# Latent attention: 35 more unused matmuls among the first projections, spreads and score tiles

## The chip, the cores and the metric

The kernel runs on all 8 cores of one Trainium2 chip. Its time is the device time of the slowest core, in microseconds, so an edit counts only as far as it moves the end of that core. Core 1 was the slowest in the profiled execution, and all rows below are of core 1.

## The reference

Four sublayers follow each other on a stream of 1024 tokens per batch entry and 512 features, each with a layer norm ahead and a residual sum behind: gated linear attention, a feed-forward with 4-bit weights, latent attention, and a sparse feed-forward. The change touches the third:

```python
q_latent = x @ wq_d
kv_latent = x @ wkv_d
q = (q_latent @ wq_u).reshape(b, s, HEADS, HALF)
k = (kv_latent @ wk_u).reshape(b, s, HEADS, HALF)
v = (kv_latent @ wv_u).reshape(b, s, HEADS, HEAD_DIM)
q = q * cos + _rotate_half(q) * sin
k = k * cos + _rotate_half(k) * sin
attn = softmax(einsum('bqhd,bkhd->bhqk', q, k) * scale)
out = einsum('bqhk,bkhd->bqhd', attn, v).reshape(b, s, d) @ wo
```

Here x is the normed stream, there are 16 heads, each latent has 64 features, a head has 16 rotated features for queries and keys and 32 for values.

## The kernel before

In latent attention each core computes the keys and values of all tokens that it attends to and the queries of its own 256 tokens. TensorE's program is written out by hand. First the normed rows are turned (`turn`), then two blocks of latents are made (`latents`). After that a list called `FIRST` gives the order of the pieces, one letter each:

- `("p", n)` is `project(n)`: six matmuls (two outputs, each as three products of high and low halves, L74 to L76), with 64 rows of weights. Units 1 and 4 are queries, 256 columns; the others are keys, 512 columns.
- `("s", m)` is `spread(m)` (L2722): four matmuls with 32 rows, which place the rotated heads in pairs.
- `("a", i)` is `query_scores(i)` (L2733): two matmuls with 64 rows each on different halves of the rows. VectorE takes their maximum (`maximum`, L2575).
- `("v", i)` is `value(i)`: three matmuls with 64 rows into `sums[i % 2]`, copied out by ScalarE (`copy_values`, L2420).
- `("top", q)` turns the maxima of a quad (L2740) once VectorE has joined them (`join_top`, L2581).

Behind `FIRST` come 32 steps with key scores (`key_scores`, L2751), whose exponentials ScalarE takes (L2496), and from the fourth step on the products of probabilities and values (`weigh_values`, L2769 and L2774), with 128 rows.

Projections, spreads, scores and tops share three buffers, `ring`, in turn: `wait_ring` makes each piece wait until the reader of the piece three places ahead is done. For a projection that reader is VectorE's table product (`multiply`, L2560); for a spread ScalarE's copy (L2437 or L2440); for a score tile VectorE's maximum. A rotated unit goes `multiply` on VectorE, an addition on GpSimd (L2397), a rounding on ScalarE (`high_rotated`, L2425) and a difference on VectorE (`low_rotated`, L2565); only then can its spreads be made. VectorE's queue is in a fixed order: the table products, `low_rotated` 0 to 2, then the maxima, with `low_rotated(3)` behind the first, `multiply(4)` behind the fourth, `low_rotated(4)` behind the fifth, `multiply(5)` behind the sixth, `low_rotated(5)` behind the seventh, and `join_top(0)` behind the eighth.

`keep_warm(count)` issues `count` matmuls of 128x128 weights on 512 columns of finished weights into `sums[1]` (L2661). Nothing reads their result. They carry no semaphore.

Of the kernel before, what the change touches and what calls it, by code (L numbers as in the profile page):

```python
# [2232 lines left out]
def latent_attention(nc, stream, ident, norm, own_norm, latent, sparse, cos_sin, own_cos_sin, x_own, region,  # L2233
# [10 lines left out]
    with Scope(nc, "att") as s:  # L2244
# [79 lines left out]
        def b_tile(i):  # L2324
# [6 lines left out]
                 ("a", 3), ("p", 4), ("a", 4), ("v", 1), ("a", 5), ("p", 5), ("a", 6), ("s", 3), ("v", 2), ("a", 7), ("s", 4),  # L2331
                 ("v", 3), ("a", 8), ("top", 0), ("s", 5), ("v", 4), ("a", 9), ("v", 5), ("a", 10), ("v", 6), ("a", 11),
                 ("v", 7)]
        SPREAD_AFTER = {12: 6, 13: 7, 14: 8, 17: 9, 19: 10, 21: 11}
        STEPS1 = []
        for i in range(B_TILES):
# [3 lines left out]
            if (LEAD + i) % 8 == 1 and LEAD + i <= A_TILES + 1:  # L2340
                STEPS1[i].append(("top", (LEAD + i) // 8 - 1))
            if LEAD + i in SPREAD_AFTER:
                STEPS1[i].append(("s", SPREAD_AFTER[LEAD + i]))
        ORDER1 = [tile for tile in FIRST if tile[0] != "v"] + [tile for step in STEPS1 for tile in step]
        PLACE = {tile: n for n, tile in enumerate(ORDER1)}

        def ring_of(kind, i):
            return ring[PLACE[kind, i] % len(ring)]
# [59 lines left out]
        def _(act):  # L2408
# [23 lines left out]
            def copy_spread(m):  # L2432
                kind, quad, half = SPREADS[m]
                pairs = slice(2 * quad, 2 * quad + 2)
                act.wait_ge(spread_done, m + 1)
                if kind == "k":
                    act.activation(k_pairs[:, pairs, half * TB:(half + 1) * TB], ring_of("s", m)[:], ACT.Identity,  # L2437
                                   bias=latent.unit_row).then_inc(spread_copied, 1)
                else:
                    act.copy(q_pairs[:, pairs, :], ring_of("s", m)[:, :, 0:OWN]).then_inc(spread_copied, 1)  # L2440
# [43 lines left out]
            for i in range(B_TILES):  # L2484
# [11 lines left out]
                act.activation(probs[i % SLOTS], ring_of("b", i)[:], ACT.Exp).then_inc(exp_done, 1)  # L2496
                if LEAD + i in SPREAD_AFTER:
                    copy_spread(SPREAD_AFTER[LEAD + i])
                if i == 8 * 2:
# [157 lines left out]
        def _(pe):  # L2657
            def keep_warm(count):

                for _ in range(count):  # L2660
                    pe.matmul(sums[1][:], latent.hi[:, 0:P], latent.hi[:, 0:TB], start=True, stop=True)  # L2661
# [137 lines left out]
            step = {"p": project, "s": spread, "v": value, "a": query_scores, "b": key_scores, "top": turn_top}  # L2799
            for kind, i in FIRST:  # L2800
                step[kind](i)
                if (kind, i) in (("p", 0), ("p", 2)):
                    keep_warm(6 if i == 0 else 4)
            for n, tiles in enumerate(STEPS1):
                for kind, i in tiles:
                    step[kind](i)
# [270 lines left out]
def latent_sublayers(nc, stream, ident, token_norm, latent, cos_sin, own_cos_sin, w_sparse, out, stored):  # L3077

    with Scope(nc, "la") as keep:
        x_own = keep.sb("x_own", [P, OWN_TILES, DIM])  # L3080
        region = keep.sb("region", [P, 6 * 2 * TB])
        att_hi, att_lo = (keep.sb(x, [P, QUADS, OWN], F32R) for x in ("att_hi", "att_lo"))
        halves = keep.sb("halves", [P, 2 * WIDE], F32R)
        wo_hi, wo_lo = halves[:, 0:WIDE], halves[:, WIDE:2 * WIDE]
        own_norm = Norm(keep, OWN_TILES)
        sparse = SparseInputs(keep, stream, latent, w_sparse)
        o_hi_done, o_lo_done, own_done = keep.sem("o_hi_done"), keep.sem("o_lo_done"), keep.sem("own_done")
        latent_attention(nc, stream, ident, token_norm, own_norm, latent, sparse, cos_sin, own_cos_sin, x_own, region,
                         att_hi, att_lo, halves, wo_hi, wo_lo, o_hi_done, o_lo_done, own_done)
        sparse_feed_forward(nc, ident, own_norm, latent, sparse, x_own, region, att_hi, att_lo, halves, out, stored)  # L3090
# [124 lines left out]
```

## Time and profile before

| what | us |
|---|---|
| median of three runs | 1087.94 |
| lowest and highest of the three | 1059.5 and 1120.98 |
| profiled execution | 1059.69 |
| span of its slowest core (1) | 1057.8 |
| span of its fastest core (6) | 1046.7 |
| TensorE busy in the span | 979.9 |
| VectorE busy in the span | 701.7 |
| ScalarE busy in the span | 350.8 |

Times in the rows are microseconds from the start of the span of core 1. The granted clock (PEclk) is the part of TensorE's full 2.4 GHz that it was given: 1.00 or, at 1.2 GHz, 0.50; a value between is a mean over the stretch. A matmul's duration in the timeline is from start to end and overlaps with the next one's; what counts in a row of them is the distance from start to start.

### The profile page before, as it was taken

What the parts mean: (1) busy time and instruction counts of PE and PEld (TensorE: products, weight loads), DVE (VectorE), ACT (ScalarE), POOL (GpSimd) and SP (SyncE); (2) the same over time, 40 slices, a digit from 0 to 9 for tenths busy, and PEclk for the clock granted to TensorE, in tenths of its full rate; (3) what the DMA queues carried; (4) which work ended last, traced back from release to release, by engine and by line L of the source; (5) the groups of instructions that cost most, each with busy time, mean ns of one, the idle gap of its engine ahead of it and who ended that gap; (6) DMA issues with size and microseconds to landing.
All of it is one profiled execution on the core that took longest, in us unless ns stands there. A gap on an engine that the chain in (4) does not pass through costs nothing. (4 is left out here: it accounts for less than half of the span.)

```text
span 1057.8 us, 13713 instructions; the slowest of 8 cores (1046.7 to 1057.8 us)
## 1 busy us (share of the span) xinstructions
PE 979.9 (93%) x5379; PEld 798.4 (75%) x5379; DVE 701.7 (66%) x1087; ACT 350.8 (33%) x553; POOL 117.4 (11%) x217
## 2 busy tenths in 40 slices
PE   4996778887998999999999999999999998999998
PEld 3885467767886888888888888888888875555997
DVE  5587737765785876656766666766665477566776
ACT  2565514422231222221222212222122233567542
POOL 0001148673011000000000000000000003200000
PEclk9998889999999999999999999999999996599999
DMA  5155530314106412222012221122000021202510
GB/s 163 31 130 141 129 76 1 66 21 111 26 21 164 121 33 60 60 60 56 19 47 60 60 60 34 28 59 60 1 1 1 1 81 49 81 2 82 190 50 21
DMA packets 51713, 64.93 MB, mean 61 GB/s; under 512 B 24800, under 2 KB 38976, under 8 KB 49984
## 3 DMA queue, kind: packets, MB, share of 16 engines
q1 hardware_dynamic: 46432, 63.12, 21.7%
q10 hardware_dynamic: 5216, 0.92, 0.5%
q8 instruction: 43, 0.70, 0.3%
q14 instruction: 22, 0.18, 0.1%
HBM read 57.00 MB, written 7.01 MB: 61 GB/s over the span
## 5 line engine op out<-in xcount | busy, mean ns | idle before, releaser
L316 DVE TENSOR_TENSOR fp_hidden<-fp_gelu,fp_up 128x512 f32<-128x512 f32 x64 | 43.8, 686 | 122.8 <-PE fp_up L76 122.8
L365 ACT ACTIVATE fp_gelu<-fp_gate 128x512 f32<-128x512 f32 x64 | 38.2, 598 | 248.8 <-PE fp_gate L76 248.8
L294 DVE TENSOR_TENSOR k_stream<-k_stream,fp_down 128x512 f32<-128x512 f32 x128 | 87.3, 686 | 42.0 <-PE fp_down L76 40.3
L371 ACT CAST fp_h_hi<-fp_hidden 128x512 fp32r<-128x512 f32 x64 | 39.6, 618 | 86.4 <-DVE fp_hidden L316 86.4
L121 POOL TENSOR_TENSOR k_rstd<-k_var,k_power 128x4 f32<-128x4 f32 x4 | 4.0, 1008 | 558.4 <-DVE k_var L115 558.4
L74 PE MATMUL fp_up<-f_feats,f_first_hi 128*128 128x512 f32 x128 | 50.7, 396 | 3.3 <-DVE fp_hidden L316 3.3
L2575 DVE TENSOR_REDUCE att_half_top<-att_ring 128x2 f32<-128x1024 f32 x32 | 38.9, 1223 | 19.6 <-PE att_ring L2733 19.5
L74 PE MATMUL fp_gate<-f_feats,f_first_hi 128*128 128x512 f32 x128 | 50.0, 390 | 1.9 <-DVEq L253 1.9
L75 PE MATMUL fp_up<-f_feats,f_first_hi 128*128 128x512 f32 x128 | 50.4, 394 | 0.0
L76 PE MATMUL fp_up<-f_feats,f_first_lo 128*128 128x512 f32 x128 | 50.3, 393 | 0.0
L76 PE MATMUL fp_gate<-f_feats,f_first_lo 128*128 128x512 f32 x128 | 49.8, 389 | 0.0
L75 PE MATMUL fp_gate<-f_feats,f_first_hi 128*128 128x512 f32 x128 | 49.8, 389 | 0.0
L74 PE MATMUL fp_down<-f_first_hi,fp_h_hi 128*128 128x512 f32 x128 | 49.8, 389 | 0.0
L75 PE MATMUL fp_down<-f_first_lo,fp_h_hi 128*128 128x512 f32 x128 | 49.8, 389 | 0.0
L76 PE MATMUL fp_down<-f_first_hi,fp_h_lo 128*128 128x512 f32 x128 | 49.8, 389 | 0.0
L74 PE MATMUL fp_gate<-f_feats,fp_w_hi 128*128 128x512 f32 x128 | 49.8, 389 | 0.0
L75 PE MATMUL fp_gate<-f_feats,fp_w_hi 128*128 128x512 f32 x128 | 49.8, 389 | 0.0
L76 PE MATMUL fp_gate<-f_feats,fp_w_lo 128*128 128x512 f32 x128 | 49.8, 389 | 0.0
L74 PE MATMUL fp_up<-f_feats,fp_w_hi 128*128 128x512 f32 x128 | 49.8, 389 | 0.0
L75 PE MATMUL fp_up<-f_feats,fp_w_hi 128*128 128x512 f32 x128 | 49.8, 389 | 0.0
L76 PE MATMUL fp_up<-f_feats,fp_w_lo 128*128 128x512 f32 x128 | 49.8, 389 | 0.0
L74 PE MATMUL fp_down<-fp_w_hi,fp_h_hi 128*128 128x512 f32 x128 | 49.8, 389 | 0.0
(416 smaller groups left out, 2567.4 us busy)
## 6 DMA issues: line engine op xcount, KB each, us to landing
f_early<-codes SPq DMA_DIRECT2D x8, 768.0 KB
f_early<-scales SPq DMA_DIRECT2D x8, 768.0 KB
fp_words<-codes SPq DMA_DIRECT2D x8, 768.0 KB
fp_scale<-scales SPq DMA_DIRECT2D x8, 768.0 KB
k_stream<-w_sparse SPq DMA_DIRECT2D x4, 1024.0 KB, 8.2
la_first<-w_sparse SPq DMA_DIRECT2D x4, 1024.0 KB, 6.1
k_home<-w_sparse SPq DMA_DIRECT2D x4, 1024.0 KB, 7.4
f_early<-qkv SPq DMA_DIRECT2D x6, 576.0 KB, 7.8
```

Source lines behind the costliest of these rows:

```text
L74: pe.matmul(out, w_hi, x_hi, start=start, stop=False)
L75: pe.matmul(out, w_hi, x_lo, start=False, stop=False)
L76: return pe.matmul(out, w_lo, x_hi, start=False, stop=stop)
L121: pool.tensor_tensor(norm.rstd[:, rows], norm.var[:, rows], norm.power[:, rows], ALU.pow).then_inc(norm.rstd_done, 1)
L294: dve.tensor_tensor(tile, tile, down_ps[j][:], ALU.add).then_inc(added, 1)
L316: dve.tensor_tensor(hidden[:, c, :], gelu[:, c, :], up_ps[c][:], ALU.mult).then_inc(product_done, 1)
L365: act.activation(gelu[:, c, :], gate_ps[c][:], ACT.Gelu_apprx_tanh).then_inc(gelu_done, 1)
L371: act.copy(h_hi[:, n % 2, c, :], hidden[:, c, :]).then_inc(h_hi_done, 1)
L2575: dve.tensor_reduce(dst, ring_of("a", i)[:], AX.X, ALU.max, negate=True).then_inc(max_done, 1)
```

## The change

A table `FILLERS` gives, for a piece of `FIRST`, how many unused matmuls follow it. Before, six followed projection 0 and four followed projection 2. Now there are six and five behind these, and three or four behind each of ten other pieces, up to projection 4. That is 45 where there were 10.

```diff
+        FILLERS = {("p", 0): 6, ("p", 1): 4, ("p", 2): 5, ("s", 0): 4, ("s", 1): 4, ("p", 3): 4, ("a", 0): 3, ("a", 1): 3,
+                   ("a", 2): 3, ("s", 2): 3, ("a", 3): 3, ("p", 4): 3}
         SPREAD_AFTER = {12: 6, 13: 7, 14: 8, 17: 9, 19: 10, 21: 11}
@@
             for kind, i in FIRST:
                 step[kind](i)
-                if (kind, i) in (("p", 0), ("p", 2)):
-                    keep_warm(6 if i == 0 else 4)
+                keep_warm(FILLERS.get((kind, i), 0))
```

The order of the pieces in `FIRST` is not changed:

```python
FIRST = [("p", 0), ("p", 1), ("p", 2), ("s", 0), ("s", 1), ("p", 3), ("a", 0), ("a", 1), ("a", 2), ("s", 2), ("v", 0),
         ("a", 3), ("p", 4), ("a", 4), ("v", 1), ("a", 5), ("p", 5), ("a", 6), ("s", 3), ("v", 2), ("a", 7), ("s", 4),
         ("v", 3), ("a", 8), ("top", 0), ("s", 5), ("v", 4), ("a", 9), ("v", 5), ("a", 10), ("v", 6), ("a", 11),
         ("v", 7)]
```

## Rows read from the trace of the kernel before

**Rows 1.** The page: TensorE's granted clock in 40 slices of the span, in tenths.
```profile
PEclk9998889999999999999999999999999996599999
```
**Rows 2.** The cores: span and mean granted clock.
```profile
core 1: 1057.8 us, clock 0.963
```
**Rows 3.** Windows of 5 us: length, busy time by engine, clock, DMA.
```profile
core 1: us, PE busy (x) PEld busy (x) DVE busy (x) ACT busy (x) POOL busy (x), PEclk, DMA share, GB/s
...
875.00:880.00 5.00, 4.08 (x24) 2.69 (x24) 2.80 (x6) 1.46 (x3) 2.62 (x2) 1.00 0.17 72
880.00:885.00 5.00, 3.71 (x16) 1.97 (x12) 2.96 (x4) 1.77 (x3) 2.19 (x2) 0.71 0.00 0
...
890.00:895.00 5.00, 5.00 (x20) 4.14 (x19) 3.90 (x5) 0.89 (x2) 0.73 (x1) 0.50 0.00 0
...
920.00:925.00 5.00, 5.00 (x54) 2.40 (x46) 2.52 (x3) 1.99 (x2) 0.00 (x0) 0.70 0.01 3
```
**Rows 4.** Timeline of TensorE, 877 to 904 us: start, duration, line, tiles, idle before.
```profile
877.66 1.19 PE L2661 MATMUL att_sums<-k_narrow_hi 128*128 128x512 f32 x4
878.78 0.73 PE L2722 MATMUL att_ring<-la_halves,la_w_hi 32*128 32x512 f32 x4
879.68 0.50 PE L2722 MATMUL att_ring<-la_halves,la_w_hi 32*128 32x256 f32 x4 [0.16 <-DVE la_halves L2565]
880.81 0.50 PE L74 MATMUL att_ring<-la_w_hi,k_narrow_hi 64*128 64x512 f32 x1 [0.63 <-DVE la_region L2560]
...
885.90 1.22 PE L2722 MATMUL att_ring<-la_halves,la_w_hi 32*128 32x512 f32 x4 [1.03 <-DVE att_half_top L2575]
...
889.44 0.58 PE L74 MATMUL att_ring<-la_w_hi,k_narrow_hi 64*128 64x256 f32 x1 [0.31 <-DVE att_half_top L2575]
...
892.98 0.62 PE L75 MATMUL att_ring<-la_w_lo,k_narrow_hi 64*128 64x512 f32 x1
...
894.69 0.62 PE L76 MATMUL att_ring<-la_w_hi,k_narrow_lo 64*128 64x512 f32 x1
...
903.17 0.38 PE L2740 MATMUL att_ring<-k_ident,att_top 128*8 128x128 f32 x1 [1.55 <-DVE att_top L2581]
```
**Rows 5.** Timeline of VectorE, 887 to 901 us.
```profile
887.03 3.48 DVE L2575 TENSOR_REDUCE att_half_top<-att_ring 128x2 f32<-128x1024 f32 x3
...
895.42 1.23 DVE L2560 TENSOR_TENSOR la_region<-att_ring,la_first 128x1024 f32<-128x1024 f32 x1 [0.70 <-PE att_ring L76]
...
898.68 2.20 DVE L2565 TENSOR_TENSOR la_w_lo<-la_region,la_w_hi 128x512 fp32r<-128x512 f32 x1 [0.90 <-ACT la_w_hi L2425]
```
**Rows 6.** Timeline of TensorE around the first filler groups, 870 to 874 us.
```profile
870.72 1.07 PE L2661 MATMUL att_sums<-k_narrow_hi 128*128 128x512 f32 x4
871.72 0.49 PE L74 MATMUL att_ring<-la_w_hi,k_narrow_hi 64*128 64x512 f32 x1
872.06 0.39 PE L75 MATMUL att_ring<-la_w_lo,k_narrow_hi 64*128 64x512 f32 x1
...
872.99 0.39 PE L76 MATMUL att_ring<-la_w_hi,k_narrow_lo 64*128 64x512 f32 x1
873.31 1.65 PE L2661 MATMUL att_sums<-k_narrow_hi 128*128 128x512 f32 x6
```
**Rows 7.** Timeline of TensorE, 918 to 924 us.
```profile
918.54 1.08 PE L2769 MATMUL att_sums<-la_region,att_values 128*32 128x256 f32 x8
...
923.26 0.50 PE L2733 MATMUL att_ring<-att_k_pairs,att_q_pairs 64*128 64x512 f32 x2
923.60 0.39 PE L2751 MATMUL att_ring<-att_q_pairs,att_k_pairs 64*128 64x256 f32 x4
```
**Rows 8.** Timeline of ScalarE, 911 to 914 us.
```profile
911.42 0.59 ACT L2420 COPY att_values<-att_sums 128x512 f32<-128x512 f32 x1 [1.12 <-PE att_sums L76]
911.90 1.03 ACT L2496 ACTIVATE la_region<-att_ring 128x1024 f32<-128x1024 f32 x1
913.43 1.11 ACT L2437 ACTIVATE att_k_pairs<-att_ring,k_home 128x1024 fp32r<-128x1024 f32 x1 [0.49 <-PE att_ring L2722]
```

## The prediction

> **What bounds the kernel now.** I read the page first. TensorE is the busiest engine, and its granted clock dips twice, once early and once in slices 34 and 35 [rows 1]. The second dip lies in latent attention. The profiled execution took 1059.69 us, of which the slowest core's span is 1057.8 us [rows 2]; 1.9 us lie around it. My sum is made against these 1059.69 us. The median of the three runs shown is 1087.94 us, 28.3 us above, and the lowest of them is 1059.5 us.
>
> The windows come next [rows 3]. From 875 to 880 us the clock is 1.00. From 880 to 885 it is 0.71, from 890 to 895 it is 0.50 with TensorE busy for all of the 5.00 us, and from 920 to 925 it is 0.70 again. Full clock is 2.4 GHz and 0.50 is 1.2 GHz. If 0.71 is a mean of the two levels, the clock fell at about 882.1 us; by the same reading it came back at about 923 us. So about 41 us run at half clock.
>
> Then the timeline of TensorE [rows 4]: up to 903 us the engine waits in a few places, 0.16 us ahead of the second spread, 0.63 us ahead of the fourth projection, 1.03 us ahead of the third spread, 0.31 us ahead of the fifth projection, and then 1.55 us ahead of the transpose of the tops. The last one is ended by VectorE [rows 4, 5]. From 890 to 895 us there is no wait: half clock makes TensorE the bound there.
>
> **What the change does.** Ten unused 128x128x512 matmuls in two groups (six and four) become 45 in twelve groups: 35 more, ten groups more. They write `sums[1]`, which the first tile of values that uses it (`value(1)`) writes only later, so no wait and no semaphore comes in. No DMA, no VectorE, ScalarE or GpSimd work is added. What is added is time in TensorE's own queue, all of it between 876 and about 896 us; what is queued behind each group is the next projection, spread or score tile, and VectorE's table product or maximum waits for that.
>
> **Price of one filler group at full clock.** Fillers are spaced like the other full-height matmuls, 0.233 us: the five spacings inside the six fillers at 873.31 take 1.65 - 0.39 = 1.26 us, of which 0.10 is more than 5 x 0.233 [rows 6]. The borders cost too. The last matmul of projection 0 starts at 872.99 and the first filler at 873.31, which is 0.09 over the spacing. Before it, the four fillers from 870.72 to 871.42 (three spacings) are followed by the projection's first matmul at 871.72 (0.07 over) and its second at 872.06 (0.11 over). So a group of n between two pieces of one height costs 0.233n + 0.37 us. Where the neighbours are of different height already (64 rows against 32), half the border, 0.19, is there today.
>
> The Trainium skill has a rule for this border: "TensorEngine Tiling (Array Packing)", Key Properties, says that changing the tiling mode drains TensorE. The trace agrees in sign, with 0.07 to 0.11 us over the spacing at each border. By the rule ten more groups of 128-row fillers among 64- and 32-row work speak against the change; without any border cost the sum below would be about 3 us smaller.
>
> **Step 1, up to projection 3.** More fillers: 4 behind projection 1, 1 more behind projection 2, 4 behind each of spreads 0 and 1, so 13 x 0.233 = 3.03 us. Borders: 0.37 + 0.37 + 0.19 = 0.93 us. They fill waits of 0.16 + 0.63 = 0.79 us [rows 4]. Net +3.2 us: projection 3 starts at 880.81 + 3.2 = 884.0 us.
>
> **Step 2, from projection 3 to the end of projection 5.** I take full clock here, because fillers now stand between all pieces as they do from 870 to 880 us, where the clock is 1.00. Useful work: projections 3 and 5 at 6 x 0.233 = 1.4 us each; projection 4 with half the columns 0.7; six score tiles at 0.34 (923.26 to 923.60, [rows 7]) 2.04; the third spread about 0.7 (0.73 for its four matmuls at 878.78, [rows 4]); two value tiles 2 x 3 x 0.233 = 1.4. Together 7.6 us. Fillers: 4 + 9 + 3 + 3 + 3 = 22 x 0.233 = 5.1 us. Borders: five groups at 0.37 and two at 0.19, 2.2 us. Sum 14.9 us, so projection 5 ends at 898.9 us. Before, its last matmul started at 894.69 and took 0.62, so it ended at 895.3 us [rows 4], with VectorE's product right behind at 895.42 [rows 5]. **Projection 5 is 3.6 us later.** The 14.5 us that this stretch took (880.81 to 895.3, waits and half clock included) shrink to 7.6 us of useful work, fillers and borders put 7.3 us in their place, and the 3.2 us of step 1 and some tenths stay. VectorE doesn't hold TensorE up in this: a maximum costs 1.16 us (3.48 for three, [rows 5]), a score tile with its fillers 0.34 + 0.70 + 0.37 = 1.41 us.
>
> **Step 3, from projection 5 to the first tops.** This stretch doesn't depend on TensorE's clock. The product at 895.42 goes to GpSimd, ScalarE and back to VectorE (898.68, 2.20 us), then come the eighth maximum and `join_top`, and the transpose at 903.17 had waited 1.55 us for that [rows 4, 5]. All of it moves by 3.6 us, to 906.8 us. A faster TensorE only waits longer there.
>
> **Step 4, behind the tops.** No filler stands behind projection 4. What follows are matmuls of 64 and 32 rows and then a wait. In the kernel before, such work did not bring the clock back in 35 us, although the engine was busy for all of 890 to 895 us [rows 3]; it came back about 4.5 us after the first products of weights and values with 128 rows (918.54, [rows 7]). Before it fell, the engine had done its last filler (877.66 plus 1.19 is 878.85 us, [rows 4]), two spreads and part of a projection, with two of the waits above. After the change the same kind of work follows the last filler, from about 895 us on, and then the wait for the tops. So I expect the clock to fall before the tops or soon behind them instead of at 882 us, and the stretch from the tops to the products of values to run at half clock as today. If it falls only after the tops there may be about 2 us of full clock in it, and a microsecond at full clock does the work of two; I take a gain of 1 us between 0 and 2. Net: +3.6 - 1.0 = **+2.6 us, 1062.3 us**. Bounds of the unknowns: no border costs -3, the moment at which the clock returns +-1.5 (a third of the 4.5 us that it took behind the first products), the microseconds behind the tops -1 to +1; so 1058 to 1066 us for this case.
>
> **Rivals.**
> *The clock holds to the end.* The Trainium skill, "TensorE: Matmul & The Clock Gate", says in the section on why this matters for your kernels that the clock stays up as long as there are no longer idle gaps between bursts of matmuls. By that rule the dip would be gone. As a mechanism here: from the tops (903.17) to the sixth block of key scores (923.60) TensorE needs 20.4 us at half clock. At full clock ScalarE would set the pace: its queue holds four spread copies, 3 x 1.11 + 0.6 = 3.9 us, four value copies 4 x 0.59 = 2.4 us, six exponentials 6 x 1.03 = 6.2 us [rows 8], 12.5 us, and about 1 us at hand-overs: 13.5 us. That gives 6.9 us back, 3.6 are spent: -3.3 us, 1056.4 us. For it: half the dip is cured in any case. Against it: the stretch from 890 to 895 us, without one wait, stayed at 0.50, and it had fallen behind 64- and 32-row work with waits under 0.7 us. The rule is not borne out in that stretch.
> *The clock falls as early as before (ends slower).* If the fillers between the pieces aren't enough once projection 3 starts, the 22 fillers of step 2 and some two ahead of it run at half clock, 0.427 us each (four spacings from 892.98 to 894.69, [rows 4]), 10.2 us, with 11 before them at 0.233, 2.6 us, and borders of 3.1 us; waits of 0.16 + 0.63 + 1.03 + 0.31 = 2.1 us take some of it. +13.8 us, 1073.5 us. It decides from the point where the clock reads 0.50 at 884 us. Against it: with groups of four to six fillers between the pieces up to 878.85 us the clock read 1.00 [rows 3], and the change puts three to five between all of them.
> *The borders are hidden.* If they cost nothing, step 1 gives 2.2 us, step 2 12.7 us, projection 5 ends at 895.7 us, VectorE becomes the bound, and the sum is about +0.3 us less the 1 us behind the tops: 1059.0 us.
>
> **Chances.** Clock holds to about the tops and falls again, with border costs: 0.62. Borders hidden: 0.12. Clock holds to the end: 0.17. Falls early: 0.09. Predicted is the likeliest, 1062.3 us; its own range is 1058 to 1066 us. For the whole range the low end is 1054 us, below the rival that gains. At the high end the early fall (1073.5 us) is inside, and since the median shown for the kernel before stands 28.3 us above its own profiled execution, a median of this kernel can too: 1062.3 + 28.3 is 1090.6, so 1091 us. Two per cent, about what a measurement of this kernel can tell from no change, is 21 us. None of the cases reaches it: same 0.93, faster 0.02, slower 0.05.
>
> **What would show it.** The clock in the windows from 880 to 895 us: 1.00 (early fall: 0.50). A group of four fillers at about 1.3 us from piece to piece. The last matmul of projection 5 near 898.6 us; the transpose of the tops near 906.8 us with a wait longer than 1.55 us. The clock at 0.50 again from 909 to 918 us; if it reads 1.00 there, step 4 is wrong. The first exponential (911.90 before, [rows 8]) 2 to 3 us later; if it comes earlier than before, the rival that gains is right.

## The result and the profile after

Both kernels ran 22 times, and the changed kernel takes 0.45% more time than the kernel before: the ratio is 1.0045, with a 95% interval from 1.0035 to 1.0056. On the median of the kernel before, 1058.41 us, that is +4.8 us (3.7 to 5.9). In some executions, whatever the kernel, one die gets a lower clock and the time is longer: the ratios in this text leave them out, the changed kernel's median over all runs, 1064.68 us, and the 1087.94 us ahead of the prediction hold them, and in the profiled execution of the run *kick* below they are cores 4 to 7, left out there. The profiled executions took 1059.69 us before and 1061.85 us after, with core 7 the slowest after.

Those two differ by only 2.2 us because projection 0 starts somewhere between 860 and 872 us on every core in both, by work that the change doesn't touch. I therefore measure from the first matmul of projection 0, on each core, and take means of the eight cores:

| distance from projection 0, us | before | after | difference |
|---|---|---|---|
| last matmul of projection 5 starts | 22.91 | 26.81 | +3.9 |
| transpose of the first tops | 31.38 | 35.26 | +3.9 |
| first products of weights and values | 46.76 | 50.63 | +3.9 |
| end of the core's span | 185.78 | 189.88 | +4.1 |

The clock, read from windows of 1 us: before, it falls at 10.1 to 11.0 us and comes back at 48.4 to 52.0 us. After, it falls at 30.8 to 32.9 us and comes back at 53.4 to 56.3 us. So full clock lasts about 20 us longer, the time at half clock shrinks from between 37 and 41 us to between 20 and 24 us, and the kernel is slower.

The windows of core 7 after, which answer to [rows 3]:

```profile
core 7: us, PE busy (x) PEld busy (x) DVE busy (x) ACT busy (x) POOL busy (x), PEclk, DMA share, GB/s
880.00:885.00 5.00, 5.00 (x22) 3.12 (x21) 0.78 (x1) 2.12 (x3) 0.53 (x1) 1.00 0.00 0
...
890.00:895.00 5.00, 5.00 (x24) 3.15 (x24) 2.74 (x3) 1.61 (x2) 0.48 (x1) 1.00 0.00 0
895.00:900.00 5.00, 4.39 (x22) 2.74 (x20) 4.96 (x5) 0.99 (x2) 1.34 (x2) 1.00 0.00 0
900.00:905.00 5.00, 2.17 (x9) 1.09 (x9) 4.08 (x3) 3.09 (x5) 4.86 (x3) 0.64 0.00 0
905.00:910.00 5.00, 4.63 (x16) 3.06 (x17) 2.52 (x3) 1.96 (x3) 2.65 (x2) 0.50 0.16 20
```

From 880 to 895 us TensorE has no gap, at full clock. From 900 to 905 us it works for only 2.17 of 5 us, and the clock falls in there. The timeline of TensorE on the same core, which answers to [rows 4, 7]:

```profile
870.14 0.49 PE L74 MATMUL att_ring<-la_w_hi,k_narrow_hi 64*128 64x512 f32 x1
...
882.46 0.49 PE L74 MATMUL att_ring<-la_w_hi,k_narrow_hi 64*128 64x512 f32 x1
...
886.49 0.50 PE L2735 MATMUL att_ring<-att_k_pairs,att_q_pairs 64*128 64x512 f32 x2
886.92 0.95 PE L2663 MATMUL att_sums<-k_narrow_hi 128*128 128x512 f32 x3
887.80 0.50 PE L2735 MATMUL att_ring<-att_k_pairs,att_q_pairs 64*128 64x512 f32 x2
...
896.91 0.39 PE L76 MATMUL att_ring<-la_w_hi,k_narrow_lo 64*128 64x512 f32 x1
...
897.86 0.73 PE L2724 MATMUL att_ring<-la_halves,la_w_hi 32*128 32x512 f32 x4 [0.32 <-DVE att_half_top L2577]
...
902.89 0.80 PE L2735 MATMUL att_ring<-att_k_pairs,att_q_pairs 64*128 64x512 f32 x2 [1.39 <-ACT att_q_pairs L2442]
905.37 0.38 PE L2742 MATMUL att_ring<-k_ident,att_top 128*8 128x128 f32 x1 [1.68 <-DVE att_top L2583]
...
920.74 1.08 PE L2771 MATMUL att_sums<-la_region,att_values 128*32 128x256 f32 x8
```

A score tile with three fillers takes 887.80 - 886.49 = 1.31 us. The waits of 0.63, 1.03 and 0.31 us of [rows 4] are gone. Behind projection 5 there are new ones, 0.32 us for a maximum on VectorE and 1.39 us for ScalarE's copy, and 1.68 us for the tops, where 1.55 us were. VectorE's queue, which answers to [rows 5]:

```profile
895.02 1.23 DVE L2577 TENSOR_REDUCE att_half_top<-att_ring 128x2 f32<-128x1024 f32 x1 [0.58 <-PE att_ring L2735]
896.16 0.42 DVE L2567 TENSOR_TENSOR la_w_lo<-la_region,la_w_hi 128x256 fp32r<-128x256 f32 x1
896.49 1.22 DVE L2577 TENSOR_REDUCE att_half_top<-att_ring 128x2 f32<-128x1024 f32 x1
897.63 1.22 DVE L2562 TENSOR_TENSOR la_region<-att_ring,la_first 128x1024 f32<-128x1024 f32 x1
...
900.89 2.20 DVE L2567 TENSOR_TENSOR la_w_lo<-la_region,la_w_hi 128x512 fp32r<-128x512 f32 x1 [0.91 <-ACT la_w_hi L2427]
```

From the product to the difference it is 900.89 - 897.63 = 3.26 us, and in [rows 5] 898.68 - 895.42 = 3.26 us, so this chain takes as long as before. What is new is how it starts. In the kernel before VectorE waited 0.70 us for the last matmul of projection 5 and took the product 0.11 us behind its end. Now that matmul ends at 896.91 + 0.39 = 897.30 us, and the product starts 0.33 us later, because VectorE works without a pause from the fifth maximum (895.02) on. On the mean of the eight cores the end of projection 5 comes 3.7 us later than before, and the product 3.9 us.

### The profile page after: what moved, and what is told of

It reads as the page before. It is cut to its first block and busy times, and to the rows that moved or that the text cites. A ratio compares the mean times of both kernels' runs of the same rounds, so it can differ in the third digit from the quotient of the medians.

```text
span 1060.0 us, 13783 instructions; the slowest of 8 cores (1049.5 to 1060.0 us)
## 1 busy us (share of the span) xinstructions
PE 985.1 (93%) x5414; PEld 801.4 (76%) x5414; DVE 701.0 (66%) x1087; ACT 351.6 (33%) x553; POOL 118.7 (11%) x217
```

## The experiments

All are built from the changed kernel. The clock column gives where it fell and came back, from projection 0. Distances are means of the named cores. Apart from *kept* and *kick* each row is one execution. Its whole time also holds the start of projection 0, which lies anywhere between 853 and 872 us, so distances are compared and not times: *none* took 1056.42 us beside 1058.75 us for the kernel before, and yet its cores end 1.2 us later from projection 0.

| run | projection 5 | tops | products | end | clock falls, returns |
|---|---|---|---|---|---|
| early | 25.99 | 34.46 | 49.83 | 188.61 | 15.6 to 18.7, 51.7 to 55.2 |
| more | 30.04 | 38.49 | 53.86 | 193.36 | 34.3 to 36.2, 56.6 to 59.6 |
| none | 24.31 | 32.78 | 48.16 | 187.00 | ahead of 6, 49.7 to 53.4 |
| ones, seven cores | 25.1 | 33.6 | 49.0 | 187.6 | 17.6 to 19.2, 51.7 to 53.4 |
| ones, core 7 | 31.50 | 39.97 | 55.35 | 193.87 | 7.0, 58.2 |
| rows64, cores 1 and 6 | 23.09 | 31.9 | 47.3 | 186.1 | 27.1, 51 |
| rows64, other six | 34.8 | 43.3 | 58.6 | 197.8 | 5.0, 32; 39, 63 |
| late | 27.66 | 38.06 | 57.04 | 194.33 | doesn't fall |
| held, cores 2, 4, 5, 6 | 26.8 | 35.3 | 48.8 | 186.1 | doesn't fall |
| held, cores 0, 1, 3, 7 | 26.8 | 35.3 | 57.0 | 196.0 | 37.6 to 38.0, 58.5 to 61.6 |
| twos_held, cores 1, 2, 7 | 23.3 | 31.8 | 45.4 | 182.7 | doesn't fall |
| twos_held, core 0 | 35.86 | 48.52 | 72.00 | 210.51 | 6.7 |
| kept | 24.26 | 32.75 | 46.78 | 184.06 | doesn't fall |
| kick, cores 0 to 3 | 22.7 | 33.8 | 48.5 | 185.7 | 10.8 to 11.9, 34.7 to 35.8 |

**Where the time goes: early, more, none.**

```diff
         FILLERS = {("p", 0): 6, ("p", 1): 4, ("p", 2): 5, ("s", 0): 4, ("s", 1): 4,
-                   ("p", 3): 4, ("a", 0): 3, ("a", 1): 3, ("a", 2): 3, ("s", 2): 3, ("a", 3): 3, ("p", 4): 3}
+                   }                                                                            # early
+                   ("p", 3): 6, ("a", 0): 5, ("a", 1): 5, ("a", 2): 5, ("s", 2): 5, ("a", 3): 5, ("p", 4): 5}    # more
-        FILLERS = {("p", 0): 6, ("p", 1): 4, ... , ("p", 4): 3}                                   # shortened here
+        FILLERS = {("p", 0): 0}                                                                 # none
```

> Only the groups up to spread 1 stay (6, 4, 5, 4, 4 fillers behind projections 0, 1, 2 and spreads 0, 1); the 22 behind projection 3 and later are gone. Distances are from the start of projection 0, mean of the cores: before 22.9 us to the last matmul of projection 5 and 31.4 us to the first tops, changed kernel 26.8 and 35.2. My theory (each filler is paid in TensorE's queue where it fills no wait, and the later ones trade their time against half clock): projection 3 starts 3.2 us later than before, the clock falls about 2 to 4 us behind the last filler, so near 14 us, the rest runs at half clock as before, and projection 5 is at 25.5 to 26.5 us, the tops at 34 to 35 us. Rival (the 22 late fillers are the cost, the early ones fill waits): projection 5 at about 23 us and the tops at 31.5 us.

> The changed kernel with two more fillers in each of the seven groups behind projection 3 and later, 14 more at unchanged borders. If TensorE's queue is the only limit in this stretch, each costs 0.233 us: projection 5 at 26.8 + 3.3 = 30.1 us, tops and end 3.3 us later too. If VectorE's or ScalarE's chain were part of the limit, less.

> No filler behind any piece of the list, the ten of the kernel before gone too. My theory: the clock falls earlier, in the first projections (3 to 9 us from projection 0), the ten fillers were paid with 2.3 us and borders, so projection 5 is within 1.5 us of the 22.9 us before. Rival (the ten fillers hold the clock where it counts): projection 5 at 25 us or later.

*early*: 13 of the 35 fillers cost 25.99 - 22.91 = 3.1 us at projection 5, although the clock falls at 15.6 us or later (near 14 us was expected). The 22 that follow add only 0.8 us: they are paid with what full clock gives back. The rival fell. *more*: 14 fillers move projection 5 by 30.04 - 26.81 = 3.23 us, 0.231 us each, and the tops and the products by the same. TensorE's queue is the whole limit where these fillers stand, up to the fifth score tile. *none*: the clock falls ahead of 6 us, and projection 5 is 1.4 us later than before, a little within the 1.5 us that I had given; the ten fillers of the kernel before are worth 1.2 us at the end.

**How much filler holds the clock: ones, rows64.**

```diff
+        FILLERS = {("p", 0): 6, ("p", 1): 1, ("p", 2): 4, ("s", 0): 1, ("s", 1): 1, ("p", 3): 1, ("a", 0): 1, ("a", 1): 1,
+                   ("a", 2): 1, ("s", 2): 1, ("a", 3): 1, ("p", 4): 1}    # ones
-            def keep_warm(count):
+            def keep_warm(count, rows=slice(0, P)):                                             # rows64
@@
-                    pe.matmul(sums[1][:], latent.hi[:, 0:P], latent.hi[:, 0:TB], start=True, stop=True)
+                    pe.matmul(sums[1][:], latent.hi[rows, 0:P], latent.hi[rows, 0:TB], start=True, stop=True)
@@
-                keep_warm(FILLERS.get((kind, i), 0))
+                keep_warm(FILLERS.get((kind, i), 0), KV_ROWS)
```

`KV_ROWS` are the upper 64 of the 128 rows. The four unused matmuls ahead of projection 0 keep 128 rows.

> The ten added groups have one filler each, and projection 2 has four. My theory of the border (0.37 us a group beside 0.233 us a filler): a group of one takes about 0.6 us between two pieces of one height. If the clock holds up to projection 5 as with three, projection 5 is at about 21.5 us from projection 0 and the tops at 30 us, 1.4 us ahead of the kernel before. Rival (one filler is not enough, the clock falls before 884 us as without them): each costs 0.43 us and borders at half clock, projection 5 at 26 to 28 us.

> All 45 fillers behind the pieces use 64 rows of weights in place of 128, as many and at the same places. If what keeps the clock up is only that TensorE is busy without gaps, as the rule of the rival says, the clock holds up to about 31 us from projection 0 as in the changed kernel, and the borders vanish: projection 5 up to 2.5 us earlier than 26.8 us. If the height of the work matters, the clock falls while these fillers run, as it does in the kernel before behind 64- and 32-row work, and projection 5 comes at 32 us or later.

*ones* hit neither theory: on seven cores the clock falls at about 18 us, in the middle of the groups, and projection 5 comes at 25.1 us; on core 7 it falls at 7.0 us, and the fillers at half clock take projection 5 to 31.5 us. So one execution of one program holds both outcomes, core by core. In *rows64* the same split is wider. The windows of core 1, and then those of core 0 of the same run:

```profile
core 1: us, PE busy (x) PEld busy (x) DVE busy (x) ACT busy (x) POOL busy (x), PEclk, DMA share, GB/s
871.00:876.00 5.00, 5.00 (x26) 3.20 (x24) 2.70 (x4) 1.94 (x3) 2.37 (x2) 1.00 0.00 0
876.00:886.00 10.00, 10.00 (x52) 7.38 (x52) 6.62 (x7) 3.43 (x5) 1.80 (x2) 1.00 0.01 2
```

```profile
core 0: us, PE busy (x) PEld busy (x) DVE busy (x) ACT busy (x) POOL busy (x), PEclk, DMA share, GB/s
863.00:868.00 5.00, 5.00 (x14) 3.91 (x12) 3.03 (x4) 1.02 (x2) 1.34 (x3) 0.51 0.00 0
868.00:878.00 10.00, 10.00 (x28) 6.44 (x27) 0.74 (x1) 2.22 (x3) 1.26 (x1) 0.50 0.01 2
878.00:888.00 10.00, 10.00 (x30) 6.90 (x30) 5.36 (x6) 1.73 (x2) 1.66 (x1) 0.50 0.00 0
...
890.00:895.00 5.00, 4.68 (x24) 3.29 (x23) 4.51 (x6) 0.91 (x2) 0.82 (x2) 0.96 0.00 0
```

In the stretches shown up to 888 us both cores have TensorE busy without a gap. Core 1 stays at full clock, core 0 stays at half clock through 25 us of it. So work without gaps does not by itself bring full clock back. Height counts: with 128-row fillers at the same places all eight cores held the clock to 30.8 us in the changed kernel, to 34.3 in *more*, to 37.6 in *held* and throughout in *late*, which ran on the same chip as *rows64*. But height is not all of it, since two cores held the clock with the low fillers too, to 27 us, and the other six had it back at 32 us, ahead of the tops, with matmuls of 64 and 32 rows alone since projection 0. What decides between the cores stays open.

Where the clock held, projection 5 came 3.7 us earlier than in the changed kernel, where I had priced 3.1 us for the borders. On core 1 a score tile with its three fillers takes 880.26 - 879.34 = 0.92 us, against 1.31 us in the changed kernel:

```profile
879.34 0.51 PE L2735 MATMUL att_ring<-att_k_pairs,att_q_pairs 64*128 64x512 f32 x2
879.57 0.85 PE L2663 MATMUL att_sums<-k_narrow_hi 64*128 64x512 f32 x3
880.26 0.51 PE L2735 MATMUL att_ring<-att_k_pairs,att_q_pairs 64*128 64x512 f32 x2
```

The tile's second matmul (0.51 us for the two) overlaps with the first filler here. How much of the difference is border and how much overlap stays open.

**Can the clock be held to the products of values, and what is that worth: late, held, twos_held.** A second list places fillers behind later pieces. They go to the bank of the value tile that comes next, once that bank has been copied. *late* has 44 of them behind 26 pieces, *held* and *twos_held* the 21 of the list below; *twos_held* has besides only two in each of the ten groups that the change added, and four behind projection 2:

```diff
+            def keep_warm_late(count, made):
+                if count:
+                    pe.wait_ge(val_copied, made - 1)
+                for _ in range(count):
+                    pe.matmul(sums[made % 2][:], latent.hi[:, 0:P], latent.hi[:, 0:TB], start=True, stop=True)
+        LATE_FILLERS = {("p", 5): 1, ("s", 3): 1, ("s", 4): 1, ("v", 3): 2, ("a", 8): 4, ("top", 0): 1, ("v", 4): 1,
+                        ("v", 5): 2, ("v", 6): 1, ("v", 7): 2, ("s", 6): 2, ("s", 7): 2, ("s", 8): 1}    # held, twos_held
@@
+            made = 0
             for kind, i in FIRST:
                 step[kind](i)
                 keep_warm(FILLERS.get((kind, i), 0))
+                if kind == "v":
+                    made = i + 1
+                keep_warm_late(LATE_FILLERS.get((kind, i), 0), made)
@@
                     step[kind](i)
+                    keep_warm_late(LATE_FILLERS.get((kind, i), 0), TILES)
```

> The changed kernel with 44 more fillers behind the fifth score tile and up to the third block of key scores, each written to the bank of the value tile that comes next once that bank has been copied. It tests the rival in which the clock holds to the end. By that rival's price the stretch from the tops to the sixth block of key scores shrinks from 20.4 to about 13.5 us if the fillers fit into TensorE's waits there: end 5 to 7 us earlier than in the changed kernel, 2 to 3 us ahead of the kernel before. If ScalarE and VectorE don't leave that much room, the gain is smaller; if the clock falls all the same, it is 8 to 12 us slower than the changed kernel.

> The changed kernel with 21 more fillers in place of the 44 of the run named late, put mostly where TensorE waits up to the third block of key scores: 9 from projection 5 to the first tops, 12 behind. Distances from the start of projection 0. The clock should hold on all cores, as with 44. If the rival's price of the held clock is right (the stretch from the tops to the first products of values at ScalarE's pace), the tops stay near 35.5 us and the first products come 13.5 to 14.5 us behind them instead of 15.4, and the rest behind them is 1.8 us shorter, as in late: end at 186.5 to 188 us, against 189.9 for the changed kernel and 185.8 before. If the fillers don't fit in the waits: end at 189 us or later.

> As held, but with two fillers in each of the ten added groups and four behind projection 2, so 22 fewer than in the changed kernel ahead of projection 5. By the price of 0.233 us a filler and 0.37 us a group, projection 5 comes at 23 to 24 us from projection 0 if the clock holds, the end at 183 to 185 us, up to 3 us ahead of the kernel before. If two are too few to hold the clock, some cores fall at 5 to 18 us as in the run with ones, and their projection 5 comes at 27 us or later: no gain.

*late*: no core loses the clock, but the 44 fillers take 19.0 us from the tops to the products where the changed kernel takes 15.4. It ends 4.5 us behind the changed kernel, where 5 to 7 us ahead of it was expected: the fillers don't fit into the waits. *held* shows what a held clock is worth on the four cores that kept it: from the tops to the products 48.8 - 35.3 = 13.5 us where it was 15.4, and the end 3.8 us ahead of the changed kernel, but still 0.3 us behind the kernel before. The other four lost the clock 2.3 to 2.7 us behind the tops and paid for the fillers at half clock, 196 us, and the slowest core is one of them. The two states side by side, core 2 and core 1:

```profile
core 2: us, PE busy (x) PEld busy (x) DVE busy (x) ACT busy (x) POOL busy (x), PEclk, DMA share, GB/s
...
896.00:901.00 5.00, 4.29 (x18) 2.12 (x17) 3.13 (x3) 2.31 (x4) 3.19 (x2) 1.00 0.07 14
```

```profile
core 1: us, PE busy (x) PEld busy (x) DVE busy (x) ACT busy (x) POOL busy (x), PEclk, DMA share, GB/s
...
902.00:907.00 5.00, 4.43 (x15) 2.31 (x16) 2.82 (x3) 1.85 (x3) 2.87 (x2) 0.80 0.13 19
907.00:912.00 5.00, 5.00 (x13) 2.86 (x13) 1.57 (x3) 1.17 (x2) 0.00 (x0) 0.50 0.94 383
```

*twos_held* shows that two fillers a group are enough on most cores: projection 5 at 23.3 us and the end at 182.7 us, 3.1 us ahead of the kernel before, about as forecast from the price of a filler (23 to 24 us, and an end at 183 to 185 us). Cores 3 and 5 lost the clock at 28.9 us and had it back at 32.3 us, in time for the tops, and end at 183.3 us. But cores 4 and 6 lost it at 34 us and end at 193.0 and 191.4 us, and core 0 fell at 6.7 us and needed 210.5 us. The execution took 1082.09 us beside 1058.75 us for the kernel before.

**A version that beats both: kept, kick.**

```diff
+        FILLERS = {("p", 0): 6, ("p", 1): 3, ("p", 2): 4, ("s", 0): 3, ("s", 1): 3, ("p", 3): 3, ("a", 0): 2, ("a", 1): 2,
+                   ("a", 2): 2, ("s", 2): 2, ("a", 3): 2, ("p", 4): 2}
+        LATE_FILLERS = {("p", 5): 1, ("s", 3): 2, ("s", 4): 1, ("v", 3): 2, ("a", 8): 4, ("top", 0): 3, ("v", 4): 1,
+                        ("v", 5): 2, ("v", 6): 1, ("v", 7): 2, ("s", 6): 2, ("s", 7): 2, ("s", 8): 1}    # kept
+        FILLERS = {("p", 0): 6, ("p", 2): 4}
+        LATE_FILLERS = {("v", 3): 2, ("a", 8): 6, ("top", 0): 3, ("v", 4): 1, ("v", 5): 2, ("v", 6): 1, ("v", 7): 2,
+                        ("s", 6): 2, ("s", 7): 2, ("s", 8): 1}    # kick
```

> As twos_held, with one filler more behind projection 1, spreads 0 and 1, projection 3 and spread 3, and three in place of one behind the first tops: the places behind which single cores lost the clock in twos_held. By the price of a filler: projection 5 at 24.3 us from projection 0, the tops at 32.8, the first products at 46.8, the end at 184.3 us on a core that holds the clock, 1.5 us ahead of the kernel before, ratio 0.9985. If some cores still lose it, ahead of projection 3 (end past 200 us) or behind the tops (end 191 to 194 us), the slowest core decides and the kernel is slower than before.

> The fillers of the kernel before (six and four), and then two behind value tile 3, six behind score tile 8, three behind the tops and 11 more up to the third spread of the steps. The clock is allowed to fall at 10 to 11 us and is to be brought back in the wait ahead of the tops, as it was on cores 3 and 5 of twos_held. If that works: tops at 33.5 us, first products 13.5 to 14 us later, end at 185 us, level with the kernel before. If the clock isn't back by the tops, the 14 fillers behind run at half clock: end at 192 us or later.

*kept* holds the clock on all eight cores. All end within 184.0 to 184.2 us from projection 0, where 184.3 was forecast. Against the kernel before its ratio is 0.9969 (0.9953 to 0.9985): 0.3% faster, and by its ratio also faster than the changed kernel. That is 3.3 us (1.6 to 5.0), and the distances show 1.7 us of it. Core 5, windows and then TensorE's timeline around the tops:

```profile
core 5: us, PE busy (x) PEld busy (x) DVE busy (x) ACT busy (x) POOL busy (x), PEclk, DMA share, GB/s
...
890.00:900.00 10.00, 9.98 (x46) 5.85 (x45) 8.34 (x8) 3.62 (x7) 4.65 (x4) 1.00 0.00 0
900.00:910.00 10.00, 9.27 (x38) 5.00 (x38) 6.73 (x7) 3.47 (x7) 4.74 (x2) 1.00 0.35 125
```

```profile
900.53 1.18 PE L2669 MATMUL att_sums<-k_narrow_hi 128*128 128x512 f32 x4
...
902.44 0.27 PE L2748 MATMUL att_ring<-k_ident,att_top 128*8 128x128 f32 x1 [0.73 <-DVE att_top L2583]
902.47 0.95 PE L2669 MATMUL att_sums<-k_narrow_hi 128*128 128x512 f32 x3
...
916.47 0.64 PE L2777 MATMUL att_sums<-la_region,att_values 128*32 128x256 f32 x8
```

From the tops to the products it is 14.0 us, where [rows 4, 7] have 15.4. The four fillers behind score tile 8 lie in the wait for the tops, which shrinks to 0.73 us. *kick* lets the clock fall at 11 us and brings it back at about 35 us, 1 to 2 us behind the tops. The tops come at 33.8 us and the products 14.7 us behind them, where 33.5 us and 13.5 to 14 were expected. Its ratio is 1.0005 (0.9991 to 1.0019), no difference from the kernel before, which is what was forecast.

## Why the prediction was right or wrong

**The size was wrong, in step 4.** The direction was right. The forecast was +2.6 us, and measured were +4.8 us (3.7 to 5.9). The term that failed is the 1 us of gain behind the tops ("if it falls only after the tops"). On all eight cores the clock fell 2.4 to 4.5 us ahead of the tops, in the stretch that by step 3 doesn't profit from it, and from the tops to the products it took 15.4 us before and after, so the gain is 0. Three smaller terms add to it. The end of projection 5 came 3.7 us later where 3.6 was forecast. VectorE's product behind it came 3.9 us later, the 0.2 us that its own queue adds. And the end of the span moved by another 0.2 us behind the products. That fits the return of the clock, on the mean 3.9 us behind the first products before and 4.4 us after, since a microsecond at half clock does half the work. Together 3.6 + 0.1 + 0.2 + 0.2 = 4.1 us from projection 0, which the interval holds; what makes the rest up to 4.8 us, if it is real, the distances don't show.

**The anchor was wrong too.** I carried the 28.3 us between the shown median and the profiled execution into the top of the range. Over 22 runs the median of the kernel before is 1058.41 us. Read against the 1087.94 us shown, 1062.3 us looks like a gain, which no step of the working says. The range of the case itself, 1058 to 1066 us, was the one to state.

**Step 1 was right.** Forecast +3.2 us at projection 3. Measured: 880.81 - 871.72 = 9.09 us from projection 0 before, 882.46 - 870.14 = 12.32 us after, +3.2 us.

**Step 2 was right**, with the clock at 1.00 as assumed (its remark on VectorE is taken up under step 3). Forecast 14.9 us from the start of projection 3 to the end of projection 5; measured 896.91 + 0.39 - 882.46 = 14.8 us. *more* confirms the 0.233 us a filler with 0.231. Of the two parts of the group's price the border alone is only bounded: the group of three behind a score tile takes 1.31 us where 1.41 was forecast.

**Step 3 was right in that TensorE's clock doesn't matter there, and 0.2 us short.** From the start of projection 5's last matmul to the tops it takes 8.5 us before, after, in *early* and in *more*. *rows64* on its two fast cores is close: projection 5 at 23.1 us at full clock and tops at 31.9 us, where the kernel before, at half clock, has 22.9 and 31.4. But that matmul ends 0.23 us sooner after its start at full clock (0.39 us against 0.62), and the chain didn't gain it. Step 2 had compared VectorE with score tiles that have fillers behind them. Behind the last group the tiles come without, and VectorE is then full from the fifth maximum to the product. On the fast cores of *rows64* this costs about 0.55 us, so bringing projection 5 forward still further would bring the tops forward by less.

**The rival that gains** was wrong for this kernel, and its price is not confirmed. I had worked out 13.5 us from the tops to the sixth block of key scores, with ScalarE as the limit. With the clock held, *held* and *twos_held* take 16.6 us for that stretch; that they take 13.5 us for the shorter one to the first products is a coincidence of numbers. Nor is ScalarE the limit in them: it is idle for 4.8 of the 13.5 us, and TensorE for none. But 12 fillers lie in the stretch, 12 x 0.23 = 2.8 us and their borders, and no run held the clock without them, so what it would take with useful work alone stays open. Core 2 of *held*, the window from the tops to the products and then the sixth block:

```profile
core 2: us, PE busy (x) PEld busy (x) DVE busy (x) ACT busy (x) POOL busy (x), PEclk, DMA share, GB/s
896.88:910.44 13.56, 13.55 (x69) 7.18 (x69) 8.44 (x7) 8.73 (x12) 2.38 (x1) 1.00 0.42 156
```

```profile
896.89 0.27 PE L2748 MATMUL att_ring<-k_ident,att_top 128*8 128x128 f32 x1 [0.71 <-DVE att_top L2583]
...
913.46 0.40 PE L2759 MATMUL att_ring<-att_q_pairs,att_k_pairs 64*128 64x256 f32 x4
```

The rule that I took from the Trainium skill, "TensorE: Matmul & The Clock Gate", Why this matters for your kernels, that the clock stays up without longer gaps, is not borne out: core 0 of *rows64* lost the clock at 5.0 us behind a longest wait of 1.00 us (ahead of projection 1), then had none for 25 us and stayed at 0.50.

**The rival of the early fall** did not happen in the changed kernel on any core of the profiled execution, but it did with fewer or lower fillers: core 7 of *ones*, core 0 of *twos_held*, six cores of *rows64*. Its price was +13.8 us over the kernel before; the six cores of *rows64* end 197.8 - 185.8 = 12.0 us behind it, with cheaper borders and the clock back at 32 us. The waits of 2.1 us that it subtracts leave out one of 0.53 us ahead of the third score tile:

```profile
884.08 0.80 PE L2733 MATMUL att_ring<-att_k_pairs,att_q_pairs 64*128 64x512 f32 x2 [0.53 <-DVE la_region L2560]
```

**The hidden borders** can be ruled out as priced: projection 5 would have ended about 0.4 us later than before and ended 3.7 us later, and *more* passed every filler on. VectorE as the bound, which that rival expected, shows only in the 0.2 us behind projection 5.

**The signs.** The clock in the windows from 880 to 895 us, the last matmul of projection 5 (26.8 us from projection 0, forecast 26.9), the tops (35.3 us, forecast 35.1) with a longer wait, and half clock behind them came as stated. The first exponential did not: it came 3.9 us later, not 2 to 3, which is again the missing gain of step 4.

## What to carry to other kernels

Unused matmuls that keep TensorE's clock up are paid one by one, 0.23 us each here, so before adding them ask which engine ends the stretch that they are to speed up. Here full clock and the waits that were filled gave back most of the fillers' cost up to projection 5, and nothing between projection 5 and the tops, where VectorE's chain sets the pace, and it was gone when TensorE set the pace again. In *kept*, which beats both kernels, there are fewer fillers ahead, some lie in waits, and they carry full clock across the wait for the tops into a stretch that TensorE bounds. Read the clock on every core, since the slowest one decides and one that loses the clock among fillers pays 0.43 us for each in place of 0.23.

## What I had not expected of the hardware

Height matters for the clock: 45 fillers with 64 rows lost it on six cores of eight at 5 us, the same 45 with 128 rows held it on all to 30.8 us, and in both TensorE's only wait up to projection 3 was the one ahead of projection 1, 1.0 and 0.8 us. It is not height alone, since those six cores had full clock back at 32 us without one tall matmul, while the kernel before, with the ten tall fillers and low work behind them, stayed at half clock to 48.4 us at the earliest. Near the margin the cores of one execution part: in *twos_held* the same program ends at 182.6 us on core 7 and at 210.5 us on core 0. And the tall matmuls need not be useful ones or at full clock to bring it back: in *kick* eight fillers ahead of the tops and three behind them did it on all of the cores 0 to 3, at 34.7 us or soon behind, against 48.4 us at the earliest in the kernel before, which has the same ten fillers up to there and then none.
